# PE reads expert numbers between the tiles of a control product, and an AND changes places with the update's last operation

## The chip, the cores and the metric

One of the eight NeuronCores of a Trainium2 chip runs the whole program. A core has TensorE (PE, matrix products; PEld is its weight load and PEldq its instruction sequencer), VectorE (DVE), ScalarE (ACT), GpSimd (POOL) and a queue that issues transfers (SP). Each engine works through its own list of instructions in order, and they wait for one another by semaphores. The metric is the device time of one execution in microseconds (us).

## The reference

The program is a post-norm attention layer followed by a mixture of experts that is iterated twice, over 8 sequences of 512 tokens with D = 256. Attention comes first and is not touched. What matters here is the second part, cut to its core:

```
ITERS, E, K, H = 2, 8, 2, 64
for _ in range(ITERS):
    ctx = concat([integrated, v])                       # 4096 tokens x 512
    shared = inl(gelu(ctx @ sw1 + sb1) @ sw2 + sb2)     # one shared expert
    routed = for each token its K = 2 experts e:
             inl(gelu(ctx @ w1[e] + b1[e]) @ w2[e] + b2[e])
    integrated, v = halting mix of shared and routed
def inl(ctrl):                                          # ctrl is 3*D wide
    a, b, g = split(ctrl, 3)
    v_next = sigmoid(a) * v - softplus(b) * (x - mu)
    x_next = x + 0.1 * sigmoid(g) * v_next
```

After the second iteration come a two-layer refinement and a layer norm.

## The kernel before

The tokens are sorted by expert into tiles of 128 rows, each of one expert; 4 tiles make a "quad" of 512 rows, and there are 18 quads. Rounds are numbered by n: 8 shared groups of the first iteration, 18 routed quads of the first iteration (from W_B = 8; called **stage B** here), 8 shared groups of the second (from W_S2 = 26), and 18 routed quads of the second (from W_D = 34; **stage D**) up to EWS = 52.

Every engine's order is written out by hand. In round n, PE does the hidden product of round n+1 (`routed_hidden`: per tile 6 matmuls in B and 12 in D, and one for the bias; L2119 to L2122), then the transposes of round n+2 (`turn`, L2002), then the control product of round n (`control`, L2024: per tile 2 matmuls in B, 4 in D). Which weights a tile needs is only known at run time: the number of its expert stands in `tile_expert`, and PE reads it into a register (`value_load`, L2108; in the trace a TENSOR_LOAD and two register instructions on PEldq). The four reads of a quad stand ahead of its hidden product (`quad_experts`). The control product writes into two PSUM slots in turn: one tile each in D, two tiles each in B. A slot is free again when ACT (in D, L1470) or DVE (in B, L1769) has taken its ReLU.

ACT in round n: the two GELUs of n+1 (L1412, L1413), casts of the transposes of n+2 (L1391), the tanhs of n (L1455 in B, L1466 in D), a table load, the logarithm of n (L1477), and a table load back. The logarithm is part of softplus and works on |b|.

DVE in round n: `product` of n-1 (L1778, L1780; waits for the logarithm), `hidden` of n+1 (L1592, L1593), the low halves of the transposes of n+2 (L1586), and then in B the ReLUs of n (L1769), `absolute` of n (L1756, an AND that clears the sign bit and for which the logarithm waits) and `first_velocity` of n-1 (L1796). In D it is `velocity` of n-1 (L1787, L1789, L1791), then `absolute` of n. The AND waits in D for `tanh_done`, the last tanh of round n. L1791 releases the store of a quad's results (SP, L1203) and further gathers (POOL, L1334).

Of the kernel before, what the change touches and what calls it, by code (L numbers as in the profile page):

```python
# [26 lines left out]
NT = TOK // P  # L27
D = 256
# [13 lines left out]
E = 8  # L42
# [826 lines left out]
def experts(nc, w, normed_dram, out):  # L869
# [7 lines left out]
    with ExitStack() as ctx:  # L877
        def sb(name, shape, dt):
            return ctx.enter_context(nc.sbuf_tensor(name, shape, dt))
# [60 lines left out]
        h_hl = sb("h_hl", [P, 2, TOK], F16)  # L940
        h_h1 = sb("h_h1", [P, 2, TOK], F16)
# [9 lines left out]
        tile_expert = sb("tile_expert", [P, SLOTS], U32)  # L951
# [41 lines left out]
        def xg_it2(q):  # L993
            i = q % D_RING
            flat, at = (xg_flat, i * NT * 2 * D) if i < 3 else (vs_flat, (i - 3) * NT * 2 * D)
            return flat[:, at:at + NT * 2 * D].rearrange("p (t n) -> p t n", t=NT)
# [77 lines left out]
        W_S1, W_B, W_S2, W_D = 0, GROUPS, GROUPS + QUADS, 2 * GROUPS + QUADS  # L1074
        EWS = 2 * GROUPS + 2 * QUADS
# [4 lines left out]
        def it_of(n):  # L1080
            return 1 if n < W_S2 else 2


        def uses(n):
            return 2 * n if n <= W_S2 else 2 * W_S2 + 4 * (n - W_S2)
# [454 lines left out]
        def _(dve):  # L1540
# [3 lines left out]
            def then():  # L1544
                dve.wait_ge(dve_step, chain.next())
# [205 lines left out]
            def absolute(n):  # L1751
                par = n % 2
                b = (ct[:, par, :, D:2 * D] if it_of(n) == 2 else ct[:, par, :, 0:D]).bitcast(U32)
                if not W_B <= n < W_S2:
                    dve.wait_ge(tanh_done, n + 1 - (QUADS if n >= W_S2 else 0))
                v.tensor_scalar(b, b, 0x7FFFFFFF, None, ALU.bitwise_and).then_inc(abs_done, 1)  # L1756
# [23 lines left out]
                v.tensor_tensor(m, m, x, ALU.mult).then_inc(dve_step, 1)  # L1780
                then()

            def velocity(n, vel):

                par = n % 2
                a, gg, m = ct[:, par, :, 0:D], ct[:, par, :, 2 * D:], rb[:, par, :, D:]
                v.scalar_tensor_tensor(a, a, 1.0, vel, ALU.add, ALU.mult).then_inc(dve_step, 1)  # L1787
                then()
                v.scalar_tensor_tensor(m, a, -10.0, m, ALU.mult, ALU.add).then_inc(dve_step, 1)  # L1789
                then()  # L1790
                v.scalar_tensor_tensor(rb[:, par, :, 0:D], gg, 1.0, m, ALU.add, ALU.mult).then_inc(ew_done, 1)  # L1791

# [60 lines left out]
            def combine1(g):  # L1853
                for t in range(g * NT, (g + 1) * NT):
                    dve.wait_ge(cb_full[t % CBS], 32 * (t // CBS + 1))
                    for k in range(2):
                        c = nwx[0][:, t, k + 1:k + 2]
                        v.scalar_tensor_tensor(xs[:, t, 0:D], cb1(t)[:, k, 0:D], c, xs[:, t, 0:D], ALU.mult, ALU.add)  # L1858
                        last = v.scalar_tensor_tensor(vs[:, t, :], cb1(t)[:, k, D:], c, vs[:, t, :], ALU.mult, ALU.add)  # L1859
                        if k == 0:  # L1860
                            last.then_inc(dve_step, 1)
                            then()
                    last.then_inc(comb_done, 1)
# [9 lines left out]
            def weigh(g):  # L1873
                dve.wait_ge(gates_done, g + 2)
                stream_weights(slice(g * NT, (g + 1) * NT), 1)

            def add_shared2(g):
                n = W_S2 + g
                dve.wait_ge(ew_done, n + 1)
                dve.wait_ge(xv_stored[g], 32)  # L1880
                for t in range(NT):
                    tt = g * NT + t
                    last = v.scalar_tensor_tensor(xs[:, tt, 0:D], rb[:, n % 2, t, 0:D], nwx[1][:, tt, 0:1],
                                                  xs[:, tt, 0:D], ALU.mult, ALU.add)
                last.then_inc(acc_done, 1)

            def turned2(n):
                lows("c" if n < W_D else "d", n - (W_S2 if n < W_D else W_D), 2 * KC)

            def hidden2(n):  # L1890
                name = f"cs{n - W_S2}" if n < W_D else f"dh{n - W_D}"
                hidden(n, name, h_hl[:, n % 2], h_h1[:, n % 2])
                if n < W_D:
                    halts(n - W_S2)

            def update2(n):
                if n < W_D:
                    g = n - W_S2
                    velocity(n, vs[:, g * NT:(g + 1) * NT, :])
                    weigh(g)  # L1900
                    add_shared2(g)
                else:
                    velocity(n, xg_it2(n - W_D)[:, :, D:])

            def product2(n):
                product(n, tokens(n - W_S2) if n < W_D else xg_it2(n - W_D)[:, :, 0:D])
# [7 lines left out]
            for n in range(W_S2, EWS):  # L1914
                if n > W_S2:
                    product2(n - 1)
                if n + 1 < EWS:
                    hidden2(n + 1)
                if n + 2 < EWS:
                    turned2(n + 2)  # L1920
                if n > W_S2:
                    update2(n - 1)
                absolute(n)
                if n + 3 < W_D:
                    combine1(n + 3 - W_S2)
            product2(EWS - 1)
# [58 lines left out]
        def _(pe):  # L1985
# [8 lines left out]
            def slot(u):  # L1994
                if u >= 2:
                    pe.wait_ge(ctrl_freed[u % 2], u // 2)
                return slot_ps(u), ctrl_filled[u % 2]
# [21 lines left out]
            def control_tile(dst, it, hl, h1, w_at):  # L2019

                parts = ((0, 2 * D), (2 * D, CTRL)) if it == 2 else ((D, CTRL),)
                for j, (stationary, moving) in enumerate(((hl, w2_top), (h1, w2_low))):
                    for a, z in parts:
                        last = t_.matmul(dst[:, a - parts[0][0]:z - parts[0][0]], stationary,  # L2024
                                         moving[:, ds(w_at + a, z - a)], start=(j == 0), stop=(j == 1))
                return last

            def control(n, hl, h1, offsets):
                it = it_of(n)
                pe.wait_ge(h_ready, n + 1)  # L2030
                for i in range(NT):
                    u = uses(n) + (i // 2 if it == 1 else i)
                    if it == 2 or i % 2 == 0:
                        dst, done = slot(u)
                    part = dst[:, (i % 2) * 512:(i % 2 + 1) * 512] if it == 1 else dst
                    tok = slice(i * P, (i + 1) * P)
                    last = control_tile(part, it, hl[:, tok], h1[:, tok], offsets[i])
                    if it == 2 or i % 2:
                        last.then_inc(done, 1)

            def turn_x(g):
                pe.wait_ge(xm_ready, g + 1)
                for c in range(KC):
                    turn(f"rx{g}_{c}", lambda t: xs[:, g * NT + t, c * P:(c + 1) * P])
# [60 lines left out]
            pe.wait_ge(tiles_ready, 1)  # L2105

            def quad_experts(q):
                return [pe.value_load(tile_expert[0:1, q * NT + i:q * NT + i + 1], min_val=0, max_val=E - 1)  # L2108
                        for i in range(NT)]

            def routed_hidden(name, chunks, es):
                dst, done = ring(name)
# [59 lines left out]
                else:  # L2172
                    turn_sorted2(n - W_D)

            def stage_hidden(n):
                if W_S2 <= n < W_D:
                    token_hidden(n - W_S2)
                    return SHARED_AT
                q = n - (W_B if n < W_S2 else W_D)
                es = quad_experts(q)  # L2180
                if n < W_S2:
                    ready("b", q, KC)
                    routed_hidden(f"bh{q}", KC, es)
                else:
                    ready("d", q, 2 * KC)
                    routed_hidden(f"dh{q}", 2 * KC, es)
                return offsets(es)

            for first, end in ((W_B, W_S2), (W_S2, EWS)):
                turn_stage(first)  # L2190
                at = stage_hidden(first)
                if first == W_S2:
                    halt_logits(0)
                turn_stage(first + 1)
                for n in range(first, end):
                    here = at
                    if n + 1 < end:
                        at = stage_hidden(n + 1)
                    if W_S2 <= n + 1 < W_D and n + 1 < end:
                        halt_logits(n + 1 - W_S2)  # L2200
                    if n + 2 < end:
                        turn_stage(n + 2)
                    control(n, h_hl[:, n % 2], h_h1[:, n % 2], here)

            pe.wait_ge(rf_in, 16 * 3)
            def turn_refined(g):
# [73 lines left out]
```

## Time and profile before

| | |
|---|---|
| time, median of 3 runs | 1543.58 us (1540.68 to 1546.76) |
| the profiled execution: its time, and its span | 1553.67 us, 1551.9 us |
| mean granted clock of TensorE in it | 0.822 |
| PE busy, share of the span | 1059.7 us, 68% |
| DVE busy | 1056.7 us, 68% |
| ACT busy | 845.2 us, 54% |
| POOL busy | 495.9 us, 32% |

No engine is busy throughout, and the mean over stages says little: what counts is which wait ends last in stages B and D. A granted clock of 1.00 means 2.4 GHz, 0.50 means 1.2 GHz. Times in the timeline are from the start of the span; "idle before" and its releaser stand in brackets behind a row.

### The profile page before, as it was taken

The page shows a single profiled execution, that of the slowest core. Times are in us where ns is not written, and L with a number is a line of the kernel's source. Part 1 is how long each engine was busy: PE and PEld are TensorE (multiplying, and loading weights), DVE is VectorE, ACT ScalarE, POOL GpSimd, SP SyncE. Part 2 cuts the span into 40 slices and gives each one's busy share as a digit, 9 for nine tenths or more (in the row PEclk, how much of TensorE's full clock was granted, in tenths as well). Part 3 has the DMA queues.
Part 4 walks back from the last instruction along what each step waited for, and adds up shares of the span by engine and source line. Part 5 has one row for each costly group of instructions (what it writes and reads, how often), then busy time and mean ns, then how long its engine had stood idle before and what let it go on. Part 6 is the DMA issues. An engine that isn't in the chain of part 4 may idle for free.

```text
span 1551.9 us, 21763 instructions
## 1 busy us (share of the span) xinstructions
PE 1059.7 (68%) x6930; PEld 654.9 (42%) x6930; DVE 1056.7 (68%) x2044; ACT 845.2 (54%) x1307; POOL 495.9 (32%) x603
## 2 busy tenths in 40 slices
PE   4677889698888983672317674467767777735776
PEld 2333545354444542440115452244455555523454
DVE  1574665566656732686658998699877777764777
ACT  1125444354544561635638997266678777763545
POOL 6103232232322231804740000753314223007651
PEclk9669889898988996875558988787788888877888
DMA  4975472818457104941233664765315334124332
GB/s 70 161 88 96 63 108 49 126 42 110 77 83 105 25 29 120 286 154 59 96 134 100 193 200 176 241 220 163 109 35 171 109 122 123 42 73 131 120 118 82
DMA packets 151756, 178.85 MB, mean 115 GB/s; under 512 B 33207, under 2 KB 127826, under 8 KB 151517
## 3 DMA queue, kind: packets, MB, share of 16 engines
q1 hardware_dynamic: 134624, 124.85, 35.7%
q0 software_dynamic: 17024, 52.58, 11.1%
q8 instruction: 66, 1.08, 0.3%
q14 instruction: 42, 0.34, 0.1%
HBM read 100.25 MB, written 76.87 MB: 114 GB/s over the span
## 4 chain that ended last, share of the span: by engine, by line
DVE 21%; PE 12%; issue 9%; ACT 9%; POOL 7%; DMA 3%; SPq 1%; DVEq 0%; ACTq 0%; POOLq 0%
POOL xs_dram L1309 3%; PE exp_ps L2119 2%; DVE e_xT L1586 2%; ACT ct L1466 2%; PE exp_ps L2024 2%; PE exp_ps L2121 2%; PE exp_ps L2120 2%; PE exp_ps L2002 2%; ACT e_xT L1391 1%; POOL xg L1348 1%; DVE rb L1780 1%; DVE rb L1778 1%; DVE xs L1858 1%; DVE vs L1859 1%; DMA rs_dram<-rb 1%
## 5 line engine op out<-in xcount | busy, mean ns | idle before, releaser
L499 ACT ACTIVATE probs<-att_ps 128x512 f32<-128x512 f32 x320 | 175.9, 609 | 173.7 <-PE att_ps L739 172.6
L561 DVE TENSOR_REDUCE neg_max<-att_ps 128x1 f32<-128x512 f32 (+3 forms) x448 | 217.1, 533 | 76.8 <-PE att_ps L730 75.2
L729 PE MATMUL att_ps<-k_stack,q_stack 96*128 96x512 bf16 (+3 forms) x512 | 163.3, 360 | 72.2 <-DVE neg_max L561 32.4
L2119 PE MATMUL exp_ps<-e_xT,w 128*128 128x128 f16 x432 | 115.3, 269 | 82.4 <-issue 58.3
L1391 ACT CAST e_xT<-exp_ps 128x512 f16<-128x512 f32 x156 | 84.5, 605 | 117.3 <-PE exp_ps L2002 117.0
L1316 POOL DMA_INDIRECT xg<-rs_dram,pos x64 | 64.5, 1007 | 216.0 <-DMA rs_dram<-rb 170.9
L739 PE MATMUL att_ps<-q_stack,k_stack 98*128 98x512 bf16 (+3 forms) x512 | 125.9, 320 | 8.9 <-DMA q_stack<-max_parts 6.7
L730 PE MATMUL att_ps<-mask_q,identb 128*128 128x128 bf16 x512 | 126.5, 253 | 0.0
L729 PEld LDWEIGHTS att_ps<-k_stack,q_stack 96*128 96x128 bf16 x512 | 54.7, 110 | 145.1 <-DVE neg_max L561 93.0
L2002 PE MATMUL exp_ps<-e_ident,xs 128*128 128x128 f32 x192 | 36.6, 352 | 115.7 <-DVE vs L1859 45.6
L2121 PE MATMUL exp_ps<-e_xT,w 128*128 128x128 f16 x432 | 115.3, 270 | 0.0
L2120 PE MATMUL exp_ps<-e_xT,w 128*128 128x128 f16 x432 | 114.1, 267 | 0.0
L406 POOL TENSOR_TENSOR wait_carrier<-wait_carrier 128x1 f32<-128x1 f32 x64 | 12.4, 194 | 299.2 <-ACT probs L499 299.2
L1586 DVE TENSOR_TENSOR e_xT<-exp_ps,e_xT 128x512 f16<-128x512 f32 x156 | 99.0, 684 | 12.7 <-ACT e_xT L1391 11.0
L2024 PE MATMUL exp_ps<-w_top,h_hl 128*128 (+2 forms) x280 | 85.9, 370 | 31.8 <-ACT rb L1470 28.5
L2119 PEld LDWEIGHTS exp_ps<-e_xT,w 128*128 x432 | 51.0, 118 | 105.4 <-issue 98.0
L1309 POOL DMA_INDIRECT xs_dram<-xs,pos x64 | 68.4, 1069 | 78.4 <-DVE pos L1748 59.2
L1466 ACT ACTIVATE ct<-exp_ps 128x768 f32<-128x768 f32 x104 | 86.8, 835 | 6.8 <-PE exp_ps L2024 5.6
L411 POOL TENSOR_SCALAR_AFFINE_SELECT probs<-probs 128x640 f32<-128x640 f32 (+2 forms) x192 | 86.9, 486 | 0.0
L2024 PE MATMUL exp_ps<-w_low,h_h 128*128 (+2 forms) x280 | 83.9, 362 | 0.0
L1778 DVE TENSOR_TENSOR rb<-rb,ct 128x1024 f32<-128x1024 f32 x52 | 63.6, 1224 | 29.7 <-ACT ct L1477 28.3
L2002 PEld LDWEIGHTS exp_ps<-e_ident,xs 128*128 128x128 f32 x192 | 30.5, 185 | 126.1 <-issue 58.4
(273 smaller groups left out, 2860.9 us busy)
## 6 DMA issues: line engine op xcount, KB each, us to landing
rs_dram<-rb SPq DMA_DIRECT2D x18, 1024.0 KB, 4.9
parts_dram<-parts SPq DMA_DIRECT2D x48, 256.0 KB, 2.7
q_stack<-parts_dram SPq DMA_DIRECT2D x96, 128.0 KB, 6.3
k_stack<-parts_dram SPq DMA_DIRECT2D x96, 128.0 KB, 9.6
xs_dram<-zeros SPq DMA_DIRECT2D x18, 520.0 KB, 8.2
xg<-xs_dram SPq DMA_DIRECT2D x18, 520.0 KB, 6.0
rs_dram<-rb SPq DMA_DIRECT2D x18, 512.0 KB, 2.9
x_in<-in_L_attn_encodings SPq DMA_DIRECT2D x8, 512.0 KB, 10.8
```

Source lines behind the costliest of these rows:

```text
L499: nc.scalar.activation(probs[:, pair % 4, u, :], src, ACT.Exp).then_inc(free, 1)
L561: return v.tensor_reduce(out, scores, AX.X, ALU.max, negate=True)
L729: t_.matmul(out, stationary, moving, start=True, stop=False)
L730: return t_.matmul(out[:, at:at + P], identb[:], mask, start=False, stop=True)
L739: return t_.matmul(out, k_stack[p][:, h, i * P:(i + 1) * P], q_stack[p][:, h, i * P:TOK], start=True, stop=True)
L1309: g_.indirect_dma_start(xs_dram, IndirectOffsetOnAxis(pos[:, 2 * t + k:2 * t + k + 1], 0), xs[:, t, :], None).then_inc(pairs_moved[t // NT ...
L1466: last = s.activation(ct[:, par, i, :], raw, ACT.Tanh, scale=0.5)
L1586: v.tensor_tensor(xT[:, 1, c, :], ps[:, n % RINGS, :], xT[:, 0, c, :], ALU.subtract).then_inc(ring_freed[n % RINGS], 1)
L2024: last = t_.matmul(dst[:, a - parts[0][0]:z - parts[0][0]], stationary, moving[:, ds(w_at + a, z - a)], start=(j == 0), stop=(j == 1))
L2119: t_.matmul(o, hi, xT[:, 0, c, tok], start=(c == 0), stop=False)
L2120: t_.matmul(o, hi, xT[:, 1, c, tok], start=False, stop=False)
L2121: t_.matmul(o, lo, xT[:, 0, c, tok], start=False, stop=False)
```

## The change

`control` takes the quad `upcoming` and reads its four expert numbers: three after the second tile, one after the third. It hands them back, and the hidden product two rounds on uses them; only the first two quads of stage B still read ahead of their products, and those of the first two quads of D are read in the last shared rounds. Besides, `velocity` in stage D calls `absolute` of the next round ahead of its last operation.

```
-            def velocity(n, vel):
+            def velocity(n, vel, then_absolute=None):
...
                 v.scalar_tensor_tensor(m, a, -10.0, m, ALU.mult, ALU.add).then_inc(dve_step, 1)
+                if then_absolute is not None:
+                    absolute(then_absolute)
                 then()
                 v.scalar_tensor_tensor(rb[:, par, :, 0:D], gg, 1.0, m, ALU.add, ALU.mult).then_inc(ew_done, 1)
...
-                    velocity(n, xg_it2(n - W_D)[:, :, D:])
+                    velocity(n, xg_it2(n - W_D)[:, :, D:], n + 1 if n + 1 < EWS else None)
...
-                absolute(n)
+                if n <= W_D:
+                    absolute(n)
...
-            def control(n, hl, h1, offsets):
+            def control(n, hl, h1, offsets, upcoming=None):
                 it = it_of(n)
+                es = []
...
                     if it == 2 or i % 2:
                         last.then_inc(done, 1)
+                    if upcoming is not None and i in (1, 2):
+                        es += [expert_of(upcoming, j) for j in (range(3) if i == 1 else (3,))]
+                return es
+
+            def expert_of(q, i):
+                return pe.value_load(tile_expert[0:1, q * NT + i:q * NT + i + 1], min_val=0, max_val=E - 1)
...
-                at = stage_hidden(first)
+                at = stage_hidden(first, quad_experts(0) if first == W_B else None)
+                es = quad_experts(1) if first == W_B else None
...
-                        at = stage_hidden(n + 1)
+                        at = stage_hidden(n + 1, es)
...
-                    control(n, h_hl[:, n % 2], h_h1[:, n % 2], here)
+                    es = control(n, h_hl[:, n % 2], h_h1[:, n % 2], here, quad_of(n + 2) if n + 2 < end else None)
```

Three places show how instructions move. The first is PE in a round of stage D; before, the rows from the end of the fourth tile of the control product to the start of the hidden product are these (`ring_freed` are the PSUM rings of hidden products and transposes):

```order
L2024 REGISTER_ALU
L2024 MATMUL exp_ps<-w_low,h_h 128x256
L2108 TENSOR_LOAD tile_expert
L2108 ISA x2
L2108 TENSOR_LOAD tile_expert
L2108 ISA x2
L2108 TENSOR_LOAD tile_expert
L2108 ISA x2
L2108 TENSOR_LOAD tile_expert
L2108 ISA x2
L2119 ISA [waits ring_freed2,ring_freed1,ring_freed3,ring_freed0]
L2119 MATMUL exp_ps<-e_xT,w 128x128
```

The four reads (L2108, each with two register instructions) stand between the two products. After, the rows from the end of the second tile of the same control product (`ctrl_freed0` and `ctrl_freed1` are its two slots):

```order
L2027 MATMUL exp_ps<-w_low,h_h 128x512
L2027 REGISTER_ALU
L2027 MATMUL exp_ps<-w_low,h_h 128x256
L2049 TENSOR_LOAD tile_expert
L2049 ISA x2
L2049 TENSOR_LOAD tile_expert
L2049 ISA x2
L2049 TENSOR_LOAD tile_expert
L2049 ISA x2
L2027 ISA [waits ctrl_freed0]
```

Three reads now stand ahead of the third tile. The rows around its fourth tile, after:

```order
L2027 MATMUL exp_ps<-w_low,h_h 128x256
L2049 TENSOR_LOAD tile_expert
L2049 ISA x2
L2027 ISA [waits ctrl_freed1]
L2027 MATMUL exp_ps<-w_top,h_hl 128x512
L2027 REGISTER_ALU
L2027 MATMUL exp_ps<-w_low,h_h 128x256
L2128 ISA [waits ring_freed2,ring_freed1,ring_freed3,ring_freed0]
```

One read stands ahead of the fourth tile, and the hidden product follows the control product with no read between them.

The second place is PE in a round of stage B; before, the rows from the third tile of a control product (the second tile of a pair shares its slot) are these:

```order
L2024 MATMUL exp_ps<-w_low,h_h 128x512
L2024 ISA [waits ctrl_freed1]
L2024 MATMUL exp_ps<-w_top,h_hl 128x512
L2024 REGISTER_ALU
L2024 MATMUL exp_ps<-w_low,h_h 128x512
L2024 ISA
L2024 MATMUL exp_ps<-w_top,h_hl 128x512
L2024 REGISTER_ALU
L2024 MATMUL exp_ps<-w_low,h_h 128x512
L2108 TENSOR_LOAD tile_expert
L2108 ISA x2
L2108 TENSOR_LOAD tile_expert
```

The third and fourth tile follow the first two at once, and the reads come behind all four. After, the rows behind the second tile are:

```order
L2049 TENSOR_LOAD tile_expert
L2049 ISA x2
L2049 TENSOR_LOAD tile_expert
L2049 ISA x2
L2049 TENSOR_LOAD tile_expert
L2049 ISA x2
L2027 ISA [waits ctrl_freed1]
L2027 MATMUL exp_ps<-w_top,h_hl 128x512
L2027 REGISTER_ALU
L2027 MATMUL exp_ps<-w_low,h_h 128x512
L2049 TENSOR_LOAD tile_expert
L2049 ISA x2
```

Three reads moved in front of the third tile and one in front of the fourth, whose slot is only handed over when the fourth is done.

The third place is DVE at the end of an update in stage D; before:

```order
L1787 SCALAR_TENSOR_TENSOR ct<-ct,xg 128x4x256
L1789 SCALAR_TENSOR_TENSOR rb<-ct,rb 128x4x256 [waits dve_step]
L1791 SCALAR_TENSOR_TENSOR rb<-ct,rb 128x4x256 [waits dve_step]
L1756 TENSOR_SCALAR ct<-ct 128x4x256 [waits tanh_done]
L1778 TENSOR_TENSOR rb<-rb,ct 128x4x256 [waits ln_done]
L1780 TENSOR_TENSOR rb<-rb,xg 128x4x256 [waits dve_step]
```

The AND (L1756) stands behind the update's last operation (L1791). After:

```order
L1787 SCALAR_TENSOR_TENSOR ct<-ct,xg 128x4x256
L1789 SCALAR_TENSOR_TENSOR rb<-ct,rb 128x4x256 [waits dve_step]
L1756 TENSOR_SCALAR ct<-ct 128x4x256 [waits tanh_done]
L1793 SCALAR_TENSOR_TENSOR rb<-ct,rb 128x4x256 [waits dve_step]
L1778 TENSOR_TENSOR rb<-rb,ct 128x4x256 [waits ln_done]
L1780 TENSOR_TENSOR rb<-rb,xg 128x4x256 [waits dve_step]
```

The AND with its wait for the tanhs has moved ahead of the last operation, which is now L1793.

## Rows read from the trace of the kernel before

**Rows 1.** Chain that ended last, one round of the routed stage (start us, us, what).
```profile
1191.44 0.60 ACT g L1412
...
1196.58 0.82 PE exp_ps L2024 x4
1197.40 2.46 issue
1199.86 0.23 PE exp_ps L2119
...
1205.00 0.60 ACT g L1412
```

**Rows 2.** The same chain, its first and its last pause of that kind (sixteen in all).
```profile
1125.43 2.07 issue
...
1361.00 2.59 issue
```

**Rows 3.** Line L2108 in three stretches: duration ns min/median/max, first and last start.
```profile
L2108 PEldq TENSOR_LOAD <-tile_expert x72: 293/297/310, 1124.6 to 1362.6; - x72
...
L2108 PEldq TENSOR_LOAD <-tile_expert x4: 296/297/305, 1197.0 to 1198.9; - x4
...
L2108 PEldq TENSOR_LOAD <-tile_expert x4: 296/298/305, 1170.0 to 1172.0; - x4
```

**Rows 4.** Line L2024, register steps of tiles 0 and 1, then of tile 3.
```profile
L2024 PEldq ALU_OP  x4: 32/32/32, 1192.9 to 1193.6; - x4
...
L2024 PEldq ALU_OP  x2: 32/32/32, 1196.7 to 1196.8; - x2
```

**Rows 5.** Timeline of TensorE, third tile of that control product.
```profile
1195.60 0.49 PE L2024 MATMUL exp_ps<-w_top,h_hl 128*128 x2 [1.07 <-ACT rb L1470]
```

**Rows 6.** Timeline of ScalarE from that round's last tanh.
```profile
1197.44 0.81 ACT L1466 ACTIVATE ct<-exp_ps 128x768 f32<-128x768 f32 x1
...
1198.54 1.28 ACT L1475 ACT_TABLE_LOAD   x1
1200.42 1.15 ACT L1477 ACTIVATE ct<-ct,half 128x1024 f32<-128x1024 f32 x1 [0.59 <-DVE ct L1756]
```

**Rows 7.** Timeline of VectorE, end of that round's update.
```profile
1198.55 1.23 DVE L1791 SCALAR_TENSOR_TENSOR rb<-ct,rb 128x1024 f32<-128x1024 f32 x1
1199.69 0.69 DVE L1756 TENSOR_SCALAR ct<-ct 128x1024 uint32<-128x1024 uint32 x1
```

**Rows 8.** Windows of two rounds and of a stretch within one: us, busy us, granted clock, DMA share, GB/s.
```profile
897.01:905.23 8.22, 5.50 (x44) 3.65 (x45) 8.02 (x12) 8.12 (x10) 0.00 (x0) 1.00 0.61 194
...
1186.44:1199.86 13.42, 9.73 (x84) 7.78 (x85) 9.97 (x13) 10.78 (x17) 3.99 (x4) 0.87 0.39 117
...
1187.40:1190.40 3.00, 3.00 (x31) 2.98 (x29) 2.31 (x2) 1.90 (x2) 2.15 (x3) 0.50 0.91 278
```

**Rows 9.** Line L2108 in the first iteration's routed stage, all and one round.
```profile
L2108 PEldq TENSOR_LOAD <-tile_expert x56: 293/566/1386, 835.9 to 944.3; - x56
...
L2108 PEldq TENSOR_LOAD <-tile_expert x4: 295/645/1107, 900.9 to 904.3; - x4
```

**Rows 10.** Timeline of that round of the first iteration.
```profile
894.69 1.94 ACT L1455 ACTIVATE ct<-exp_ps 128x1024 f32<-128x1024 f32 x2 [0.36 <-PE exp_ps L2024]
...
900.52 0.10 PEld L2024 LDWEIGHTS exp_ps<-w_top,h_hl 128*128 128x128 f16 x1
...
902.37 1.98 ACT L1455 ACTIVATE ct<-exp_ps 128x1024 f32<-128x1024 f32 x2
902.71 1.29 DVE L1586 TENSOR_TENSOR e_xT<-exp_ps,e_xT 128x512 f16<-128x512 f32 x2
...
904.05 1.29 DVE L1769 TENSOR_SCALAR rb<-exp_ps 128x512 f32<-128x512 f32 x2
```

**Rows 11.** Windows around reads of line L2108: columns as in the windows above.
```profile
1169.80:1172.50 2.70, 0.54 (x4) 0.13 (x2) 2.08 (x3) 2.68 (x5) 1.97 (x3) 1.00 0.78 203
900.00:903.50 3.50, 2.51 (x16) 1.30 (x14) 3.39 (x6) 3.49 (x7) 0.00 (x0) 1.00 1.00 305
```

More of the change, by code:

```diff
@@ L2107, in quad_experts @@
             def quad_experts(q):
-                return [pe.value_load(tile_expert[0:1, q * NT + i:q * NT + i + 1], min_val=0, max_val=E - 1)
-                        for i in range(NT)]
+                return [expert_of(q, i) for i in range(NT)]
             def routed_hidden(name, chunks, es):
@@ L2173, in turn_stage, with quad_of, stage_hidden @@
                     turn_sorted2(n - W_D)
-            def stage_hidden(n):
+            def quad_of(n):
+                return None if W_S2 <= n < W_D else n - (W_B if n < W_S2 else W_D)
+            def stage_hidden(n, es):
                 if W_S2 <= n < W_D:
@@ L2178, in stage_hidden @@
                     return SHARED_AT
-                q = n - (W_B if n < W_S2 else W_D)
-                es = quad_experts(q)
+                q = quad_of(n)
                 if n < W_S2:
```

## The prediction

> **What bounds the kernel now.** I read the chain that ended last first, stage by stage. In stage D one round lasts 13.56 us (1191.44 to 1205.00) and the chain goes through ACT (GELUs, casts, tanhs), the fourth tile of PE's control product (0.82 us), a pause of 2.46 us that is put down to "issue", and the hidden product, at whose end the next GELU starts [rows 1]. The reader is to see that the pause waits for nothing: it is PE's sequencer at work. It stands in the chain sixteen times, at 2.07 us the first time and 2.59 us the last [rows 2]; the two missing ones, of D's second and third quad, lie beside other waits.
>
> The view of the reads' line says what fills it: four reads of 0.30 us, which start 0.63 us apart (1197.0 to 1198.9 in three steps) [rows 3], and 0.96 us from the last start to the first matmul at 1199.86 [rows 1, 3].
>
> Then the windows. A round of D keeps ACT busy for 10.78 of 13.42 us and PE at a mean clock of 0.87; within it the clock is 0.50 for the whole of 1187.40 to 1190.40, early in the hidden product, after the pause [rows 8]. A round of B is different: DVE is busy for 8.02 of 8.22 us [rows 8], so there the reads lie beside DVE's work, and taking them away from behind the control product gives next to nothing.
>
> **The change in D.** PE's register steps for the first two tiles of a control product begin their last one at 1193.6; for the fourth tile that step starts at 1196.8 and the first read at 1197.0 [rows 3, 4]. So the three moved reads can begin at about 1193.7, ahead of the matmuls of the second tile. The third starts 1.26 later, at 1195.0. With the full 0.96 behind it the third tile would start at 1195.96; before it starts at 1195.60, because it waits for ACT to free its slot [rows 5]. Most of the three reads therefore lies in a wait of 1.07 us that was there anyway, and 0.4 us does not. The fourth read follows the third tile's sequencing (0.4 behind its start, as in the fourth tile: 1196.58 to 1197.0 [rows 1, 3]) and brings the fourth tile to 1196.4 + 0.96 = 1197.3 instead of 1196.58. Its 0.82 us put the hidden product at 1198.2 at the latest. Against 1199.86 that is a gain of 1.7 us. The other bound is the whole pause, 2.46 us. I take 2.0: behind the 0.96 stand four ring waits that the third and fourth tile don't have (the order lists them), and the product's first matmuls queue up behind the fourth tile's.
>
> Does the rest keep up? The last tanh comes 0.6 us later, at 1198.04 instead of 1197.44. The table load follows 1.10 us behind it as before, takes 1.28 and ends at 1200.42 [rows 6], which is when the logarithm starts today. Logarithm and second table load then end as today, about 1202.87 (1200.42, 1.15 and 1.28 with small gaps). The next GELU comes at 1205.00 - 2.0 = 1203.0. So ACT, idle before that GELU until now, is just ready: a gain of about 2.1 us a round is what ACT allows with its work in this order.
>
> The AND: today it runs from 1199.69 to 1200.38, behind the last operation of 1.23 us, and ACT idles 0.59 us for it [rows 6, 7]. In its new place it waits for the last tanh, 1198.04 + 0.81 = 1198.85, and ends at 1199.54. The logarithm waits for the table load by then (1200.42), so in the new rhythm the AND's move is worth 0; in its old place it would have ended at 1200.38, just in time too. Queued behind its wait is L1791, which ends at 1200.77 instead of 1199.78. That releases a store and gathers 1 us later; the next DVE operation waits for the logarithm until 1201.57, so DVE loses nothing. I cost the move at 0 with bounds of -0.6 a round (ACT's idle time, if the tanhs come early) and +1.0 (the whole delay of L1791, if a store that lands late held up the ReLU that overwrites its buffer; but that ReLU comes behind the next round's GELUs, at 1203 or later).
>
> Sum for D: 16 x 2.0 = 32 us.
>
> **A rule that would make it smaller.** All 72 reads of the second iteration take 293 to 310 ns [rows 3]. The Trainium skill, in "DMA: Bandwidth & Descriptors", section "Latency and other measured facts", gives a floor of about 600 ns for such a load. By that figure each read would cost 0.3 us more, the third tile would come 0.9 and the hidden product 1.2 us later than I have it, and D would gain an estimated 16 x 0.8 = 13 us. The trace of D does not agree: its longest read is 310 ns.
>
> **The change in B.** Here reads do take long: 293 to 1386 ns, median 566 [rows 9]. In the round shown, transfers keep the DMA share at 1.00 from 900.0 to 903.5 [rows 11], and the reads start from 900.9 to 904.3, the longest at 1107 ns [rows 9]. A share of 0.78 in D did not lengthen them [rows 3, 11], so I ascribe it to the full load, and perhaps to the store, which reads SBUF.
>
> After the change the reads split the control product, and its second slot is late. By the same read times: they begin about 0.5 us sooner, at 900.4, with two tiles less to sequence (the four steps of D's two tiles take 0.7 [rows 4], and B's tiles have half as many). The third read then starts 2.8 later, at 903.2 (3.4 from the first to the last start, less 0.6), the third tile at 904.1, the fourth read at 904.4, its tile at 905.3, and with 0.6 for its matmuls the second slot's tanh at 905.9, 5.4 us behind the control product's first weight load at 900.52. It stands today at 903.36 (902.37 and half of 1.98) [rows 10]. DVE's ReLU waits for it, and the logarithm behind that. Whether that costs time is a question of rings. From a second-slot tanh (894.69 + 0.97 = 895.66) to the end of the low halves one DVE round on is 904.00 - 895.66 = 8.3 us [rows 10]; those feed the hidden product of two rounds on, which is 3.5 us ahead of the control product (897.01 to 900.52 [rows 8, 10]). With 5.4 that makes 17.2 us for two rounds, 8.6 each, against 8.2 now (PE's own ring is shorter: its hidden product would follow 0.5 us ahead of that tanh, 3.5 + 4.9 = 8.4). Were all four reads short, the 5.4 would lose the 1.5 us that the two long ones cost, and the ring would be 15.7 for two rounds, under DVE's own 8.02 a round: no loss. The update's end and so the store come later as well, so that the three reads are likely to fall ahead of it and the fourth into it. I take between the two, 0.3 us, for the 16 rounds whose reads move: +5 us, bounds 0 and +10 (the longest round by the rows, 8.6, less 8.0).
>
> **Sum.** -32 + 5 = -27. The profiled execution, at 1553.67 us, would come to 1526.7. It lies 10.1 above the median of the runs shown; the pauses and waits of D and B are the engines' own and have no reason to scale with that, so I subtract the same from the median: 1543.6 - 27 = **1516.6 us**.
>
> **The rivals.**
> *The clock rises in D.* The half-speed stretch follows the longest pause of PE's round. With that pause gone it may vanish: its 3 us at 0.50 are 1.5 us of lost work. ACT's 10.78 us of work then sets the round, 13.56 - 10.8 = 2.75 us less, 44 in all, and the AND's move is needed for it. Against it: three reads leave an idle piece of 1.4 us between the second and the third tile, so the pause shrinks rather than goes. Time: 1543.6 - 44 + 5 = 1505, or 1500 if B loses nothing; chance 0.18. The Trainium skill, "TensorE: Matmul & The Clock Gate", section "Why this matters for your kernels", asks for no long PE-idle gaps between bursts of matmuls, which speaks for this rival; the row at 0.50 agrees with it.
> *B's reads stay long in their new places.* If all four take 1.1 us, the 5.4 above becomes 5.4 + 2 x 0.8 = 7.0 and PE's own ring 3.5 + 6.5 = 10.0, 1.8 us a round more than now, +29 over 16 rounds: 1543.6 - 32 + 29 = 1541. With three of them long it is 9.2, +16, 1528. Against it: the transfers fill only part of a round, whose DMA share is 0.61 [rows 8]. Chance 0.13.
> *Reads of 0.57 us in D*, B's median [rows 9]: 0.27 more each, 1.1 us a round, so that 0.9 x 16 = 14 is left: 1543.6 - 14 + 5 = 1535, chance 0.04. The rule above comes to nearly the same.
> *Slower.* The moved reads of D meet the gathers and the store, whose DMA share is 0.39 over a round [rows 8], and take 1.1 us as in B. Four times 0.8 is 3.2 us against a gain of 2.0; from 0.5 us more a read on D loses. Then D costs 16 x 1.2 = 19 and B 10: 1573. Against it stand reads of 0.30 us at a share of 0.78 [rows 3, 11]. Chance 0.05, and 0.03 for what I have not thought of.
>
> **How the numbers follow.** My own case, D 1.7 to 2.46 and B 0 to 10, reaches from 1543.6 - 39 to 1543.6 - 17, that is 1504 to 1527, chance 0.57. The range takes in the clock rival at its low end, and B's rival but for its worst and the 0.57 us reads at its high end: 1499 to 1537. 0.5%, 7.7 us, is about what a measurement here can tell from no change, so faster means under 1535.9: 0.57 + 0.18 and about half of the third and fourth cases, 0.82. Same 0.11, slower 0.07.
>
> **What would show it.** Right: D's rounds fall from 13.56 to about 11.5 us, "issue" ahead of the hidden product goes from 2.5 to about 0, the idle time ahead of the third tile grows from 1.07 to about 1.4, the reads stay at 0.30 us, ACT's wait ahead of the GELU falls from 2.14 to near 0, and the AND is no longer what the logarithm waits for. B's rounds grow by 0 to 0.6 us, with DVE waiting for the tanh of the second slot. Wrong: reads over 0.5 us in D, a clock of 1.00 throughout D, or B's rounds above 9 us.

## The result

| | before | after |
|---|---|---|
| time, median | 1545.17 us (4 runs, 1540.68 to 1547.84) | 1521.04 us (4 runs, 1518.63 to 1522.67) |
| ratio to before, 95% interval | | 0.9845 [0.9817, 0.9874] |
| profiled execution: time, span | 1553.67, 1551.9 us | 1521.57, 1519.8 us |
| granted clock, mean | 0.822 | 0.831 |

The changed kernel is 24 us faster; forecast were 27. The kernel before has one run more here than in the table ahead of the prediction. Stage D gained more than forecast and stage B lost more. In the changed kernel L2108 is L2049, L2024 is L2027, L2119 to L2122 are L2128 to L2131, and L1791 is L1793.

**Stage D after.** One round of the chain that ended last, which answers to [rows 1]:

```profile
1225.04 0.60 ACT g L1412
...
1228.79 0.29 ACT rb L1470
...
1229.41 0.82 PE exp_ps L2027 x4
1230.23 0.30 issue
1230.53 0.84 PE exp_ps L2027 x4
...
1231.39 0.81 ACT ct L1466
...
1236.25 0.60 ACT g L1412
```

A round now lasts 11.21 us (1225.04 to 1236.25). The 2.46 us of "issue" ahead of the hidden product are gone, and no step of the hidden product is in the chain any more: it leads through ACT from GELU to GELU, with one detour over PE, 2.3 us from 1229.08 to 1231.39, for the third and the fourth tile of the control product. The window of a round, which answers to [rows 8] (us; busy us of PE, PEld, DVE, ACT, POOL; granted clock; DMA share; GB/s):

```profile
1191.58:1202.73 11.15, 9.58 (x86) 6.89 (x85) 10.09 (x13) 10.89 (x17) 4.28 (x5) 1.00 0.46 142
```

ACT is busy for 10.89 of 11.15 us, so D is now bound by ACT; and the granted clock is 1.00 where it was 0.87, over all of the last 13 rounds of D (1191.6 to 1337.4). The first two rounds of D gain next to nothing, 13.49 and 13.48 us after against 13.43 and 13.85: there DVE is on the chain, with work of the shared rounds still to do. The view of the reads' line, all of D after its entry and below it all of B (duration ns min/median/max, first and last start):

```profile
L2049 PEldq TENSOR_LOAD <-tile_expert x68: 294/298/310, 1138.4 to 1331.0; - x68
...
L2049 PEldq TENSOR_LOAD <-tile_expert x63: 295/308/1537, 815.4 to 945.4; - x63
```

D's reads are as short as before [rows 3]. TensorE's timeline of that round: the third and the fourth tile of the control product, and the last matmul of the hidden product.

```profile
1229.41 0.50 PE L2027 MATMUL exp_ps<-w_top,h_hl 128*128 x2 [1.27 <-ACT rb L1470]
...
1230.53 0.50 PE L2027 MATMUL exp_ps<-w_top,h_hl 128*128 x2 [0.30 <-issue]
...
1235.83 0.22 PE L2131 MATMUL exp_ps<-ones,b_parts 128*128 128x128 f16 x1
```

The idle time ahead of the third tile is 1.27 us [rows 5: 1.07] and still ends when ACT frees the slot. The hidden product ends at 1236.05, 0.2 us before the GELU starts: PE is just ahead of ACT, no more.

**Stage B after.** The chain of two rounds:

```profile
848.63 0.86 PE exp_ps L2027 x4
849.49 2.17 issue
...
853.26 1.03 ACT ct L1455
854.32 0.69 DVE rb L1769
...
855.65 1.16 ACT ct L1477
...
861.87 0.29 PE exp_ps L2128
...
865.85 0.86 PE exp_ps L2027 x4
866.71 2.26 issue
```

Between the second and the third tile stand 2.17 and 2.26 us of "issue", the three reads. The second slot's tanh (853.26) is late, and behind it ReLU, AND, logarithm, update and low halves in turn, until the hidden product of two rounds on can start at 861.87. From one control product to the one that this ring leads to, it is 848.63 to 865.85, 17.2 us for two rounds. The windows show the pair:

```profile
840.77:848.70 7.93, 5.38 (x42) 4.39 (x43) 7.74 (x12) 7.61 (x9) 0.00 (x0) 0.78 0.64 202
848.70:858.11 9.41, 6.24 (x48) 3.84 (x46) 7.84 (x12) 7.72 (x9) 0.00 (x0) 1.00 0.53 168
```

One round of 7.93 us, DVE's own pace, and one of 9.41; DVE is busy for 7.84 us of the long one. The four reads of the round from 858.11 on, in the view of their line:

```profile
L2049 PEldq TENSOR_LOAD <-tile_expert x4: 295/632/1382, 865.2 to 869.1; - x4
```

The store of that round is issued at 864.72, and the reads behind it take 0.31, 0.96, 1.38 and 0.30 us in turn.

### The profile page after: what moved, and what is told of

The parts are those of the page before. It is cut to its first block, busy times and chain, and to the rows that moved or that the text cites. A ratio compares the mean times of both kernels' runs of the same rounds, so it can differ in the third digit from the quotient of the medians.

```text
span 1519.8 us, 21763 instructions
## 1 busy us (share of the span) xinstructions
PE 1058.3 (70%) x6930; PEld 643.1 (42%) x6930; DVE 1060.3 (70%) x2044; ACT 847.7 (56%) x1307; POOL 496.8 (33%) x603
## 4 chain that ended last, share of the span: by engine, by line
DVE 18%; ACT 11%; PE 10%; issue 9%; POOL 7%; DMA 4%; SPq 1%; DVEq 0%; POOLq 0%; ACTq 0%
PE exp_ps L2027 4%; POOL xs_dram L1309 3%; ACT ct L1466 2%; ACT ct L1477 2%; PE exp_ps L2005 2%; DVE e_xT L1586 2%; POOL xg L1316 2%; POOL xg L1348 1%; ACT L1478 1%; DMA rs_dram<-rb 1%; ACT e_xT L1391 1%; DVE xs L1860 1%; DVE rb L1780 1%; DVE rb L1778 1%; DVE vs L1861 1%
## 5 line engine op out<-in xcount | busy, mean ns | idle before, releaser
L2027 PE MATMUL exp_ps<-w_top,h_hl 128*128 (+2 forms) x280 | 88.0, 377 | 64.2 <-issue 32.1
L2128 PE MATMUL exp_ps<-e_xT,w 128*128 128x128 f16 x432 | 104.0, 242 | 13.7 <-DVE e_xT L1586 12.9
L2130 PE MATMUL exp_ps<-e_xT,w 128*128 128x128 f16 x432 | 104.5, 243 | 0.0
L2129 PE MATMUL exp_ps<-e_xT,w 128*128 128x128 f16 x432 | 101.7, 237 | 0.0
L2027 PE MATMUL exp_ps<-w_low,h_h 128*128 (+2 forms) x280 | 85.4, 368 | 0.0
L796 PE MATMUL att_ps<-probs,values 128*32 128x512 f32 (+3 forms) x1024 | 75.6, 436 | 0.0
```

The source lines that it names most:

```text
L2128: t_.matmul(o, hi, xT[:, 0, c, tok], start=(c == 0), stop=False)
L2129: t_.matmul(o, hi, xT[:, 1, c, tok], start=False, stop=False)
L2130: t_.matmul(o, lo, xT[:, 0, c, tok], start=False, stop=False)
```

## The experiments

All numbers of rounds are worked out from the starts of the GELUs (L1412) in the profiled execution: in B the mean of the 17 steps between the 18 starts, in D of the last 13 steps (after: 1191.6 to 1337.4, 11.22 us; before: 1191.4 to 1368.7, 13.64 us). The clock is that of one of these rounds. The ratio is to the kernel before, timed on the same chip.

| kernel | median us | ratio, 95% interval | round of B | round of D | clock in D |
|---|---|---|---|---|---|
| before | 1545.17 | | 8.03 | 13.64 | 0.87 |
| after | 1521.04 | 0.9845 [0.9817, 0.9874] | 8.63 | 11.22 | 1.00 |
| `d_only` | 1513.22 | 0.9784 [0.9750, 0.9817] | 8.07 | 11.22 | 1.00 |
| `b_one_three` | 1511.78 | 0.9765 [0.9732, 0.9797] | 8.03 | 11.21 | 1.00 |
| `and_back` | 1527.87 | 0.9862 [0.9829, 0.9895] | 8.65 | 11.49 | 1.00 |
| `and_only` | 1544.81 | 0.9997 [0.9976, 1.0018] | 7.96 | 13.61 | 0.87 |
| `d_two_behind` | 1520.51 | 0.9824 [0.9790, 0.9858] | 8.06 | 12.01 | 1.00 |
| `d_last_four` | 1548.32 | 1.0003 [0.9986, 1.0021] | 8.04 | 13.64 | 0.75 |
| `b_load_first` | 1540.30 | 0.9952 [0.9930, 0.9974] | 9.70 | 11.22 | 1.00 |

**Only D's reads moved** (`d_only`). The places of the reads are written as a function in this and the following kernels; each bracket holds the reads that follow one tile.

```
-                    if upcoming is not None and i in (1, 2):
-                        es += [expert_of(upcoming, j) for j in (range(3) if i == 1 else (3,))]
+                    if upcoming is not None:
+                        es += [expert_of(upcoming, j) for j in reads_after(n)[i]]
...
+            def reads_after(n):
+                return ((), (), (), range(NT)) if n < W_S2 else ((), range(3), (3,), ())
```

> Stage D as in the changed kernel; in stage B all four reads stand behind the fourth tile of the control product again, as before the change. Theory (B loses 10 us because the split control product makes its second slot late, and D's gain of 38 us has nothing to do with B): B's rounds fall from a mean of 8.67 us back to about 8.1, D's stay at 11.2, the whole is about 10 us faster than the changed kernel, 1511 us. Rival (B's loss is the same four reads' sum in PE's own ring, wherever they stand): 1519 to 1521, B unchanged.

Measured 1513.22 us; B's rounds are back at 8.07 and D's stay at 11.22, as the theory has it. The waits of B from 831 to 936 (engine, line and what ended the wait: us in total, times, longest) say the same. After:

```profile
PE exp_ps L2027 <- issue: 22.9, 24, 2.3
...
DVE rb L1769 <- ACT ct L1455: 8.2, 6, 1.5
```

and with B's reads put back:

```profile
PE exp_ps L2131 <- issue: 21.9, 10, 2.9
...
DVE rb L1769 <- ACT ct L1455: 0.7, 4, 0.3
```

PE waits for its sequencer nearly as long as in the changed kernel, 21.9 against 22.9 us, but ahead of the hidden product (L2131 here) and not between the tiles; DVE's wait for the tanh falls from 8.2 to 0.7 us. It is the place of the reads in B that costs, not their sum.

**One read between B's tiles** (`b_one_three`).

```
-                return ((), (), (), range(NT)) if n < W_S2 else ((), range(3), (3,), ())
+                return ((), (0,), (), (1, 2, 3)) if n < W_S2 else ((), range(3), (3,), ())
```

> Stage D as in the changed kernel; in stage B one read stands between the second and the third tile and three behind the fourth. Theory (the lateness of the second slot decides): one short read of 0.3 us, or a long one of about 1 us, between the tiles still fits beside DVE's own 8.0 us a round, so B loses 0 to 3 us and the whole comes to 1511 to 1514. Rival (what counts is that a gap of any length parts the two halves, or the reads' sum in PE's ring): within 3 us of the changed kernel, 1518 to 1521.

B's rounds are 8.03 us, as if nothing were split; the time is that of `d_only` within their intervals. The rival falls: a gap of one read parts the halves too, and costs nothing. These two kernels are the fastest of the study; their intervals end where that of the changed kernel begins, or below it.

**The AND alone, and all but the AND** (`and_only`, `and_back`). The first is the kernel before with the AND moved, the second the changed kernel with this undone:

```
-                    velocity(n, xg_it2(n - W_D)[:, :, D:], n + 1 if n + 1 < EWS else None)
+                    velocity(n, xg_it2(n - W_D)[:, :, D:])
...
-                if n <= W_D:
-                    absolute(n)
+                absolute(n)
```

> The kernel before with the AND ahead of the update's last operation, all reads in their old places. Theory: the logarithm no longer waits 0.59 us for the AND, but it is the reads and the hidden product behind them that the next GELU waits for, so 0 to 2 us faster than before, 1543 to 1545. Rival (the AND's move gives most of D's gain, as the changed kernel's ACT no longer waits for it): 0.59 x 16 = 9 us or more, 1536 or less.

> The changed kernel with the AND back behind the update's last operation; the reads stay in their new places. Theory (with the reads off the path ACT sets D's round, and the logarithm then waits about 0.25 us a round for the AND): about 4 us slower than the changed kernel, 1525, with ACT's wait for the AND back in the trace. Rival (the AND's move gives most of D's gain): about 1540. Prediction's own price of the AND: 0, 1521.

Alone the move gives nothing that can be measured, 0.9997. ScalarE's timeline of one round says where it went:

```profile
1241.62 1.15 ACT L1477 ACTIVATE ct<-ct,half 128x1024 f32<-128x1024 f32 x1
...
1246.81 0.60 ACT L1412 ACTIVATE g<-exp_ps 128x512 f32<-128x512 f32 x1 [2.74 <-PE exp_ps L2125]
```

The logarithm (1241.62) has no wait ahead of it; the 0.59 us that it waited before [rows 6] now stand ahead of the GELU, whose wait for PE is 2.74 us instead of 2.14. With the reads moved, the AND in its old place does cost; ScalarE's timeline of `and_back`:

```profile
1228.23 0.60 ACT L1412 ACTIVATE g<-exp_ps 128x512 f32<-128x512 f32 x1
...
1234.58 0.81 ACT L1466 ACTIVATE ct<-exp_ps 128x768 f32<-128x768 f32 x1
...
1235.69 1.28 ACT L1475 ACT_TABLE_LOAD   x1
1237.27 1.15 ACT L1477 ACTIVATE ct<-ct,half 128x1024 f32<-128x1024 f32 x1 [0.30 <-DVE ct L1756]
```

The logarithm waits 0.30 us for it, and D's round is 0.27 longer than after, 3.5 us in the 13 rounds. The two medians differ by 6.8, but each was timed beside its own runs of the kernel before and the intervals of the ratios overlap, so the size rests on the rounds. What sets them is seen in the chain:

```profile
1225.77 1.16 ACT ct L1477
...
1226.95 1.24 DVE rb L1778
...
1235.40 1.23 DVE rb L1793
1236.63 0.61 DVE ct L1756
...
1237.27 1.16 ACT ct L1477
```

It leads from logarithm to logarithm (1225.77 to 1237.27, 11.50 us) through nearly all of DVE's round, with the AND as its last link, and every one of the 13 rounds takes 11.49 or 11.50. With the AND ahead of L1793, that operation of 1.23 us is off this ring, which by these rows would then be about 10.3 us (an estimate), and ACT's 11.2 sets the round.

**Two reads behind, two ahead; all four ahead of the fourth tile** (`d_two_behind`, `d_last_four`), both with B as in `d_only`.

```
-                return ((), (), (), range(NT)) if n < W_S2 else ((), range(3), (3,), ())
+                return ((), (), (), range(NT)) if n < W_S2 else ((), (0, 1), (), (2, 3))
```

and for the second kernel `((), (), range(NT), ())` for D.

> Stage B as before the change; in stage D two reads stand between the second and the third tile and two behind the fourth, ahead of the hidden product. Theory (the pause ahead of the hidden product is what cost D its time, and about 0.35 us a round of PE's is spare now): the pause comes back with about 1.2 us, the fourth tile is 0.3 sooner, so the hidden product is 0.9 later and D's rounds go from 11.2 to about 11.8 if the granted clock stays at 1.00: 1511 + 9 = about 1521. If a pause of that size brings the half-speed stretch back, 1.5 us more a round: about 1545. Rival (any read taken off the old place counts alike): half of D's gain of 2.1 a round is lost, 1511 + 17 = 1528.

> Stage B as before the change; in stage D all four reads stand between the third and the fourth tile. Theory (only the gap between the second and the third tile has cover, the wait for ScalarE to free the slot): the fourth tile is 2.0 us later and with it its tanh, the logarithm and the hidden product, D's rounds about 13.2 us, 1511 + 32 = about 1543 at a granted clock of 1.00, up to 1560 if the half-speed stretch comes back with the long pause. Rival (it is enough that the reads don't stand ahead of the hidden product): about 1511 to 1515.

The first came out at 12.01 us a round and 1520.51 us, the second at 13.64 and 1548.32, equal to the kernel before; both are what the theory gave, the second between its values for a full and a half clock. The chain of a round of `d_two_behind`, in which L2131 is the first line of the hidden product:

```profile
1232.01 0.82 PE exp_ps L2027 x4
1232.83 1.20 issue
1234.03 0.23 PE exp_ps L2131
...
1238.85 0.60 ACT g L1412
```

The pause of 1.20 us is back in the chain, and with it the hidden product. TensorE's timeline of `d_last_four`:

```profile
1239.47 0.82 PE L2027 MATMUL exp_ps<-w_top,h_hl 128*128 x2 [2.26 <-issue]
```

Here 2.26 us stand ahead of the fourth tile, whose two matmuls take 0.82 us instead of 0.50. The windows of a round of the first kernel:

```profile
1191.00:1203.00 12.00, 9.55 (x87) 6.93 (x85) 10.00 (x12) 10.77 (x18) 4.02 (x5) 1.00 0.43 127
```

and of the second, a round and the stretch from its fourth tile on:

```profile
1232.23:1245.88 13.65, 10.32 (x86) 8.42 (x85) 10.09 (x13) 10.89 (x17) 4.28 (x5) 0.75 0.38 115
1239.40:1242.00 2.60, 2.53 (x16) 1.94 (x17) 0.19 (x1) 1.03 (x2) 0.00 (x0) 0.50 0.00 0
```

With 1.20 us the clock stayed at 1.00; with 2.26 it was at 0.50 right behind the pause and 0.75 over the round. The rival that the reads only have to leave the old place falls: the gain comes from the cover ahead of the third tile.

**What lengthens B's reads** (`b_load_first`, `b_load_late`), both from `d_only`. In B the queue issues a store of 1024 KB and 0.4 us later a load of 520 KB. The first kernel puts the load first:

```
-                store_results(W_B + q, rs1_dram, q, 2 * D)
                 if q + B_RING < QUADS:
                     load_sorted(q + B_RING)
+                store_results(W_B + q, rs1_dram, q, 2 * D)
```

> Stage B's reads behind the fourth tile as before the change, D as in the changed kernel; in stage B the queue issues the load of the next quad ahead of the store of the last one, with the same wait ahead of both. In the other traces every read of B that starts 0.8 to 3.7 us behind the issue of a store takes 0.8 to 1.5 us, every other one 0.3; the load is issued 0.4 behind the store, so the two can't be told apart there. Theory (the store's transfer lengthens them): the long reads begin about 1.5 us later behind the first issue, since the store's transfer now starts behind the load's. Rival (the load, or any transfer): the long reads stand from 0.8 us behind the first issue as before. The time is that of the kernel without the swap within 0.5%, 1511, since DVE sets B's rounds.

The expectation's rule on the other traces holds in the main; a few reads at the edges of its stretch took 0.4 to 0.7 us. The question stayed open, and the expected time was wrong: 1540.30 us, 27 more, with B's rounds at 9.70. The chain of one round:

```profile
871.22 6.48 DMA rs_dram<-rb
...
877.72 1.29 DVE rb L1769 x2
879.01 0.60 DVE ct L1756
879.61 1.14 DVE rb L1798
```

Behind the load the store lands 6.48 us after the queue has issued it (4.9 from issue to landing in `d_only`), and DVE's ReLU (L1769), which overwrites the store's source, waits for that. A new ring, update to store to ReLU to update, sets the round, and nearly all reads now start ahead of the store's issue or at most 0.7 us behind it, where they are short. The second kernel parts the two transfers instead:

```
                     sync.wait_ge(ew_done, W_B + q - B_RING + 1)
+                    sync.wait_ge(h_ready, W_B + q - B_RING + 4)
```

> As the kernel with B's reads behind the fourth tile and D as changed, but in stage B the load of a quad also waits for the hidden part of the next round but two, so that it is issued about 3 us behind the store instead of 0.4. Theory (the store's transfer lengthens the reads): again only the reads that start 0.8 to 3.7 us behind the store take 0.8 to 1.5 us, or up to less than 3.7 us if the store lands sooner than its 4.9 us; those behind the load's issue take 0.3. Rival (the load): reads short until 0.8 us behind the load's issue, then long. Third (any transfer at full load): both stretches long. The time stays within 0.5% of 1511, since DVE sets B's rounds.

One run took 1515.74 us. The queue's timeline of one round, store (L1204 here) and load:

```profile
856.74 0.36 SPq L1204 DMA_DIRECT2D rs_dram<-rb  x1
860.37 0.36 SPq L1136 DMA_DIRECT2D xg<-xs_dram  x1
```

and the reads of that round: the first two, the third, and the fourth.

```profile
L2053 PEldq TENSOR_LOAD <-tile_expert x2: 899/905/911, 857.7 to 858.9; - x2
...
L2053 PEldq TENSOR_LOAD <-tile_expert x1: 302/302/302, 860.2 to 860.2; - x1
...
L2053 PEldq TENSOR_LOAD <-tile_expert x1: 294/294/294, 860.8 to 860.8; - x1
```

With the store alone on its way, reads that begin 1.0 and 2.2 us behind its issue take 0.90 and 0.91 us; those just ahead of the load's issue and 0.4 behind it take 0.30. So the store lengthens reads by itself. What loads alone do, the kernel before shows ahead of stage B: five loads are issued from 802.1 on, no store is on its way, and a quad's reads fall among them; the reads, and the window around them with a DMA share of 1.06:

```profile
L2108 PEldq TENSOR_LOAD <-tile_expert x4: 293/312/497, 805.8 to 808.1; - x4
...
805.80:808.50 2.70, 1.94 (x8) 1.56 (x8) 0.78 (x2) 1.17 (x2) 0.00 (x0) 0.50 1.06 357
```

None takes more than 0.50 us, so neither loads nor a full DMA share alone make a read as long as a store does. Beside a store the load does add: with both on their way the longest took 1.54 us (after) and 1.39 (before), with the store alone 0.92.

## Why the prediction was right, step by step

**D's pause and its cover: right.** The pause left the path, the moved reads lie in the wait for the third slot, the reads stayed at 0.30 us and ACT's wait ahead of the GELU is gone. The idle time ahead of the third tile grew to 1.27, 1.4 were forecast. `d_two_behind` and `d_last_four` show that the cover is what counts.

**D's size: too small, 16 x 2.0 = 32 for 36.** From D's first GELU to its last it is 235.8 us before (1132.9 to 1368.7) and 200.2 after (1137.2 to 1337.4): 35.6 less. It is not 16 equal steps: the last 13 gain 2.42 each, the first two 0.3 together. Two terms were off. The reads alone give 13.64 - 11.49 = 2.15 a round (`and_back`), about the 2.1 that "ACT allows with its work in this order"; that this fits so well is luck, since it is DVE's ring over the AND that sets `and_back`, and not ACT's table load. The step that failed is the AND at 0. It rested on the last tanh starting 0.6 us later than before, 6.6 us behind the GELU, so that the table load would end just when the AND does. In `and_back` the tanh starts at 6.35 (1228.23 to 1234.58): the third and the fourth tile were each charged too much; the fourth read costs its tile 0.30 us of idle time where the forecast's times leave about 0.5 (1195.96 + 0.82 = 1196.8 to 1197.3). So the table load is done 0.25 earlier than I had it, ACT could go round in 11.22, and the ring with the AND in its old place takes 11.49. Its move is worth 0 before and 0.27 after the reads are gone: a wait that is not last costs nothing until the one behind it goes.

**The clock: a rival that came true in part.** A clock of 1.00 throughout D was named as a sign against my case, and but for D's first rounds it came. Rounds whose longest pauses were 1.20 and 1.27 us ran at 1.00, those with 2.26 and 2.46 at 0.75 and 0.87. The Trainium skill, "TensorE: Matmul & The Clock Gate", section "Why this matters for your kernels", has a rule against long idle gaps between bursts of matmuls; these rows agree with its direction. ACT set the round, as that rival said, at 11.2 and not 10.8: ACT's own work is 10.89, not 10.78, and it still waits for PE ahead of the third tile's tanh, 0.2 us in a round. No run changed the clock alone, but the rows bound what it gave. The rival had the stretch at half speed at 1.5 us of lost work; from the hidden product's first matmul to the GELU behind it, it is 5.14 us with that stretch (1199.86 to 1205.00 [rows 1]) and 4.82 at 1.00 (1234.03 to 1238.85 in `d_two_behind`), so it had cost about 0.3. PE is 0.2 us ahead of the GELU now and would be about 0.1 late without the rise: by this estimate the clock gave about 0.1 of the 2.42 us a round, and the rest came from the pause.

**B: the ring was right, the value taken from it wrong.** The forecast had two rounds at 17.2 us, 8.6 each, with DVE waiting for the second slot's tanh; measured are 17.2 by the chain and 8.63 by the rounds. I took half of that loss, +5, since "the three reads are likely to fall ahead of" the store. The first two do so, or start with its issue, in every other round; in the rounds between, two of the three fall into the transfer (0.96 and 1.38 us from 865.8 on). The ring runs from one such round to the next, and the room of the round between doesn't help it, so the long and the short round alternate. The loss is 17 x 0.60 = 10 us, the upper bound of the term. `d_only` gives it back. The reads are long by the store, and not by the full load that I named first: with loads alone they took 0.50 us at most.

**The sum** fitted by luck in part: D's gain was 4 too small and B's loss 5 too small, with opposite signs. By the GELUs the two stages give -36 + 10 = -26, and the medians say -24. The spans of the two profiled executions differ by 32; 6 of that lies ahead of stage B (its first GELU at 812.5 and at 806.7), where the change touches nothing. The slower rival did not come: D's reads meet no store. Nor did B's rival with all four reads long.

## What to carry to other kernels

Move a sequencer's pause into a wait that the engine has anyway, and look stage by stage whether there is one: the same code gave 36 us where the third tile waited for its slot, and took 10 where the ring had room for one read and got three. If a dependence ring spans two rounds, read two rounds before pricing a delay, since every other round may meet another transfer. A wait that costs nothing now may be the next one, so price an edit in the rhythm that the other edits leave.

## What the hardware showed beyond that

A register read by PE's sequencer took 0.29 to 0.31 us in D, 0.3 to 0.5 us with loads alone at a DMA share of 1.06, 0.9 us while a store of 1024 KB left SBUF, and up to 1.5 us with a load beside the store. The Trainium skill, "Trainium Architecture — The Big Picture", section "What this means for kernel authors", says that the engine lanes and the DMA ports are separate sides of SBUF and don't contend; the sequencer's reads do not behave like the engines' side here, and no run tells which way they take. And the order of two transfers that are issued 0.4 us apart was worth 27 us, since the one behind lands later: 6.48 us in place of 4.9 for the store.
